# Block scores over all 128 rows of TensorE instead of four 32-row tiles, in a sparse-attention kernel

### What does this kernel compute?

```python
kc, vc = kb.mean(3), vb.mean(3)                      # 256 blocks of 4 tokens
sc = jnp.einsum('bhsd,bhnd->bhsn', q, kc) * scale
pc = msoftmax(sc, cmask)                             # only blocks that ended
oc = jnp.einsum('bhsn,bhnd->bhsd', pc, vc)
top_idx = top_k(where(not_own, pc, -1.0), 1)         # one block besides its own
sk, sv = take(kb, [own, top_idx]), take(vb, [own, top_idx])
sf = jnp.einsum('bhsd,bhskd->bhsk', q, sk) * scale
of = jnp.einsum('bhsk,bhskd->bhsd', msoftmax(sf), sv)
ow = window attention over the token and the one before it
o = g0 * oc + g1 * of + g2 * ow
```

### What was edited?

The four heads' key means are written to the diagonal of a zeroed block matrix (`k_blocks`, 128 rows by 4 heads by 128 keys for a chunk), so that one matmul over all 128 rows and 512 columns gives the scores of four heads for a chunk. Before, each head had its own matmul on 32 rows. The four mask matmuls of 128 columns become one of 512. Scores now lie one chunk to a bank, first halves alternate between two banks, and all score matmuls of the next unit follow the transposes. The evacuation of the key means is four instructions instead of one. Besides, the high and low parts of the second group of heads (`a` = 1) are made first and a unit earlier, so only the first unit of a segment gathers with unsplit keys; and the first segment's own scores move from before the loop to the third unit, with the head normalisation statistics ahead of the first block mean.

```diff
-        k_mean = sb("k_mean", [P, 2, CH, NBLK])
+        k_blocks = sb("k_blocks", [P, CH, HC, NBLK])
...
+                nc.gpsimd.memset(k_blocks[:], 0.0)
...
-        def score(u, h):
-            n = (unit(u)[1] + 1) * P
-            lo = h // 2 * NBLK
-            return ps[:, h % 2, lo:lo + n]
+        def score_banks(u):
+            g = unit(u)[1]
+            return ps[:, 0:G, :] if g else ps[:, u % 2:u % 2 + 1, :]
         def scores(u):
-            n = (unit(u)[1] + 1) * P
-            return ps[:, 0:2, :].rearrange("p b (k x) -> p k b x", k=PAIRS)[:, :, :, 0:n]
+            return score_banks(u).rearrange("p c (h n) -> p h c n", h=HC)
...
         def gathered_whole(u):
-            return u % PER < CH
+            return u % PER == 0
...
+        def halves_made(seg, a):
+            return CH * seg + CH - a
         def low_part(eng, engine, seg, a, ready):
-            eng.wait_ge(high_ready, CH * seg + a + 1)
+            eng.wait_ge(high_ready, halves_made(seg, a))
...
                         elif name == "kc":
-                            if seg >= 2 * G:
-                                act.wait_ge(s_ready, PER * (seg - g - G))
-                            out(key, k_mean[:, seg // G % 2, :, g * P:(g + 1) * P], bank[:, 0:CH * P].rearrange("p (a n) -> p a n", a=CH),
-                                ACT.Copy, scale=1.0 / R)
+                            if seg:
+                                act.wait_ge(s_ready, PER * (seg - g))
+                            for h in range(HC):
+                                rows = slice(h * DH, (h + 1) * DH)
+                                out(key, k_blocks[rows, :, h, g * P:(g + 1) * P],
+                                    bank[rows, 0:CH * P].rearrange("p (a n) -> p a n", a=CH), ACT.Copy,
+                                    last=h == HC - 1, scale=1.0 / R)
...
-                        if now and q in (1, 2):
-                            high(seg, q - 1)
+                        if now and q == 1:
+                            high(seg, 0)
...
                         evacuate_all(s, 3)
+                        if now and q == 0:
+                            high(seg, 1)
...
-                        for h in range(2 * pair, 2 * pair + 2):
-                            rows = slice(h * DH, (h + 1) * DH)
-                            nc.tensor.matmul(score(u, h), qT[rows, a, t * P:(t + 1) * P], k_mean[rows, seg // G % 2, a, 0:n],
-                                             start=True, stop=False)
-                        for h in range(2 * pair, 2 * pair + 2):
-                            last = nc.tensor.matmul(score(u, h)[:, g * P:n], identb[:], maskb[:, 0:P], start=False, stop=True)
-                        last.then_inc(first_pair if pair == 0 else s_ready, 1)
+                        kept = u - 1 if u and (g or unit(u - 1)[1]) else u - 2
+                        if kept >= 0:
+                            pe.wait_ge(exp_ready, HC * (kept + 1))
+                        for c in range(g + 1):
+                            dst = score_banks(u)[:, c, :]
+                            last = nc.tensor.matmul(dst.rearrange("p (h n) -> p h n", h=HC), qT[:, a, t * P:(t + 1) * P],
+                                                    k_blocks[:, a, :, c * P:(c + 1) * P], start=True, stop=c < g)
+                        last = nc.tensor.matmul(dst, identb[:], maskb[:], start=False, stop=True)
+                        last.then_inc(s_ready, 1)
...
                         if now:
-                            if ahead and g == 0:
-                                score_pair(s + 1, 0)
                             for c in range(g + 1):
...
-                                if ahead:
-                                    score_pair(s + 1, c if g else 1)
+                            if ahead:
+                                score_matmuls(s + 1)
...
+                    for k in range(G, GROUPS):
+                        moments(dve, xa, slots_of(k), slots_of(k), R * NORMS.index(("head", k)))
                     block_mean(0)
                     largest(0)
-                    own_scores(0, range(3))
-                    window_max(0, 0)
-                    for k in range(G, GROUPS):
-                        moments(dve, xa, slots_of(k), slots_of(k), R * NORMS.index(("head", k)))
...
-                            if q in (2, 3):
-                                low_part(dve, nc.vector, seg, q - 2, low_ready)
-                            if q == 2 and seg:
+                            if q == 1:
+                                low_part(dve, nc.vector, seg, 1, low_ready)
+                            if q == 2:
                                 own_scores(seg, range(3))
                                 window_max(seg, 0)
+                                low_part(dve, nc.vector, seg, 0, low_ready)
```

More of the change, by code:

```diff
@@ L639, in build @@
         s_ready = sem("s_ready")
-        first_pair = sem("first_pair")
         gates_ready = sem("gates_ready")
@@ L842, in filled @@
             eng.wait_ge(x_full, X_USE[key] + 1)
-        PAIRS = HC // 2
-        def score(u, h):
-            n = (unit(u)[1] + 1) * P
-            lo = h // 2 * NBLK
-            return ps[:, h % 2, lo:lo + n]
+        def score_banks(u):
+            g = unit(u)[1]
+            return ps[:, 0:G, :] if g else ps[:, u % 2:u % 2 + 1, :]
         def scores(u):
-            n = (unit(u)[1] + 1) * P
-            return ps[:, 0:2, :].rearrange("p b (k x) -> p k b x", k=PAIRS)[:, :, :, 0:n]
+            return score_banks(u).rearrange("p c (h n) -> p h c n", h=HC)
         def chunks(buf, u):
@@ L861, in build, with scores_first @@
         CHUNKS_BEFORE = [sum(unit(v)[1] + 1 for v in range(u)) for u in range(UNITS + 1)]
+        def scores_first(u):
+            return unit(u)[1] == 0 and unit(u - 1)[1] == 0
         def max_of(u):
@@ L1102, in exponentials @@
                         for h in range(HC):
-                            nc.scalar.activation(e_tok[:, s % 2, h, 0:n], score(s, h), ACT.Exp,
+                            nc.scalar.activation(e_tok[:, s % 2, h, 0:n].rearrange("p (c n) -> p c n", c=g + 1), scores(s)[:, h], ACT.Exp,
                                                  bias=max_of(s)[:, h:h + 1],
@@ L1266, in project_all, with score_matmuls @@
                             project(key)
-                    def score_pair(u, pair):
+                    def score_matmuls(u):
                         seg, g, r, a, t = unit(u)
[L1272 to L1280, removed]
-                        for h in range(2 * pair, 2 * pair + 2):
-                            rows = slice(h * DH, (h + 1) * DH)
-                            nc.tensor.matmul(score(u, h), qT[rows, a, t * P:(t + 1) * P], k_mean[rows, seg // G % 2, a, 0:n],
-                                             start=True, stop=False)
-                        for h in range(2 * pair, 2 * pair + 2):
-                            last = nc.tensor.matmul(score(u, h)[:, g * P:n], identb[:], maskb[:, 0:P], start=False, stop=True)
-                        last.then_inc(first_pair if pair == 0 else s_ready, 1)
-                    def score_pairs(u):
-                        for pair in range(PAIRS):
-                            score_pair(u, pair)
+                        if r == 0:
+                            evacuated(pe, ("qt", seg, a))
+                            evacuated(pe, ("kc", seg, 0))
+                        kept = u - 1 if u and (g or unit(u - 1)[1]) else u - 2
[7 more added lines that the diff above has]
+                        last.then_inc(s_ready, 1)
                     def gather(u):
@@ L1302, in gather @@
                         else:
-                            pe.wait_ge(low_ready, CH * seg + a + 1)
+                            pe.wait_ge(low_ready, CH * (seg + 1) if u % PER >= CH else halves_made(seg, a))
                         if u:
@@ L1325, in _ @@
                         if place == 0:
-                            score_pairs(0)
+                            score_matmuls(0)
                     for s in range(UNITS + 1):
@@ L1723, in largest @@
                             dve.wait_ge(s_ready, u + 1)
-                            nc.vector.tensor_reduce(max_of(u).rearrange("p (k b) -> p k b", k=PAIRS), scores(u), AX.X, ALU.max, negate=True).then_inc(negmax_ready, 1)
+                            nc.vector.tensor_reduce(max_of(u), scores(u), AX.XY, ALU.max, negate=True).then_inc(negmax_ready, 1)
                     def candidates(u, c):
```

### What does the profiler show before the change?

One profiled execution on the slowest core, in us unless ns is written; L12 is line 12 of the kernel. 1 busy time (PEld: TensorE's weight loads), 2 busy tenths in 40 slices (PEclk: granted clock), 3 DMA queues, 4 the chain that ended last, 5 costly groups with the idle time before them and its releaser, 6 DMA issues.

```text
span 1211.8 us, 22954 instructions; the slowest of 8 cores (1203.8 to 1211.8 us)
## 1 busy us (share of the span) xinstructions
PE 1045.8 (86%) x7652; PEld 739.8 (61%) x7652; DVE 916.8 (76%) x1801; ACT 761.1 (63%) x2365; POOL 651.9 (54%) x1072
## 2 busy tenths in 40 slices
PE   2866589989998999889988998899899988996798
PEld 1634456656676667666765666667566766664566
DVE  2462288888888888878887887888888777788586
ACT  2331477776777677667766767677777665763233
POOL 1211155666657575766758575665757567465210
PEclk9877699998998999899998999899999897997899
DMA  4000000000000000000000000000000000002000
GB/s 120 18 1 18 9 1 10 2 9 2 9 1 10 6 23 2 9 2 9 2 9 2 28 2 9 2 9 1 10 7 4 1 10 1 10 1 71 1 19 18
DMA packets 8034, 14.53 MB, mean 12 GB/s; under 512 B 1208, under 2 KB 3968, under 8 KB 7792
## 3 DMA queue, kind: packets, MB, share of 16 engines
q1 hardware_dynamic: 7920, 13.08, 3.4%
HBM read 6.80 MB, written 2.10 MB: 7 GB/s over the span
## 4 chain that ended last, share of the span: by engine, by line
PE 42%; DVE 29%; ACT 11%; issue 5%; POOL 2%; DMA 1%; DVEq 0%; ACTq 0%; POOLq 0%
PE ps L1317 7%; PE ps L1283 5%; DVE neg_max L1724 5%; DVE o_tok L1796 5%; ACT e_tok L1103 5%; DVE hot L1733 4%; PE ps L1346 4%; PE ps L1248 3%; DVE lg L1747 3%; DVE prod L1741 3%; PE ps L1286 2%; PE ps L1220 2%; PE ps L1361 2%; PE ps L1439 2%; PE ps L1243 2%
## 5 line engine op out<-in xcount | busy, mean ns | idle before, releaser
L1103 ACT ACTIVATE e_tok<-ps,neg_max 128x128 f32<-128x128 f32 (+1 forms) x384 | 157.1, 423 | 136.8 <-DVE neg_max L1724 135.9
L1317 PE MATMUL ps<-kv_part,hot 128*128 128x256 f32 x1280 | 212.2, 309 | 5.3 <-DVE prod L1741 5.3
L1317 PEld LDWEIGHTS ps<-kv_part,hot 128*128 128x128 f32 x1280 | 175.8, 194 | 25.9 <-issue 17.9
L1733 DVE TENSOR_SCALAR hot<-ps,e_top 128x512 bf16<-128x512 f32 x192 | 137.2, 737 | 40.2 <-ACT e_blk L1040 34.5
L1283 PE MATMUL ps<-k_mean,big_a 32*128 32x256 f32 (+1 forms) x1024 | 157.8, 385 | 6.0 <-ACT e_tok L1103 5.4
L971 POOL TENSOR_TENSOR terms<-v_sel,pt 128x512 f32<-128x512 f32 x126 | 143.2, 1201 | 4.9
L1741 DVE TENSOR_TENSOR prod<-ps,qs 128x512 f32<-128x512 f32 x128 | 87.8, 686 | 76.2 <-ACT v_sel L1160 75.8
L1796 DVE TENSOR_REDUCE o_tok<-terms 128x256 f32<-128x1792 f32 (+1 forms) x64 | 141.5, 2211 | 0.5 <-POOL terms L1502 0.4
L1040 ACT ACTIVATE e_blk<-ps 128x512 f32<-128x512 f32 x192 | 116.3, 631 | 28.9 <-PE ps L1346 27.1
L1346 PE MATMUL ps<-const,e_tok 128*128 128x128 f32 x768 | 121.0, 281 | 1.8 <-ACT pv_t L1040 1.2
L1283 PEld LDWEIGHTS ps<-k_mean,big_a 32*128 32x128 f32 x1024 | 79.9, 190 | 57.5 <-issue 44.8
(11 more groups left out here) (239 smaller groups left out, 2330.0 us busy)
## 6 DMA issues: line engine op xcount, KB each, us to landing
kv_prev<-kv SPq DMA_DIRECT2D x16, 254.0 KB
w<-nsa_w SPq DMA_DIRECT2D x1, 1050.0 KB
w<-nsa_w SPq DMA_DIRECT2D x2, 525.0 KB, 3.7
kv<-x SPq DMA_DIRECT2D x2, 512.0 KB, 6.9
x_store<-v_sel SPq DMA_DIRECT2D x2, 512.0 KB, 2.7
own_prod<-moe_w SPq DMA_DIRECT2D x2, 512.0 KB, 4.9
qs<-x_store SPq DMA_DIRECT2D x2, 512.0 KB, 4.7
out<-kv SPq DMA_DIRECT2D x4, 256.0 KB, 2.1
```

What stands on the lines that cost most here:

```text
L1103: nc.scalar.activation(e_tok[:, s % 2, h, 0:n], score(s, h), ACT.Exp, bias=max_of(s)[:, h:h + 1], accum_out=sums[:, t, 0, a * HC + h:a * H ...
L1317: last = nc.tensor.matmul(dst, one, kv_part[:, c, part, a * HC + h, :], start=(c == 0 and part == 0), stop=(c == g and part == PARTS - 1))
L1733: nc.vector.tensor_scalar(hot0[:, c, :], x_bank(("e", u, c)), e_top[:, 0:1], None, ALU.is_ge).then_inc(hot0_ready, 1)
```

### How long did it take before?

| what | value |
|---|---|
| median of 3 runs | 1218.21 us (1216.24 to 1225.24) |
| the profiled execution, its own time | 1213.64 us |
| its span, slowest core | 1211.8 us (the cores: 1203.8 to 1211.8) |
| TensorE matmul busy | 1045.8 us, 86% |
| VectorE busy | 916.8 us, 76% |
| ScalarE busy | 761.1 us, 63% |
| GpSimd busy | 651.9 us, 54% |
| TensorE, VectorE, ScalarE busy from 560 to 620 us (mostly a second half) | 58.00, 49.44, 45.57 of 60 us, clock 1.00 |
| the same from 500 to 560 us (mostly a first half) | 50.92, 48.03, 39.14 of 60 us, clock 0.91 |
| TensorE busy from 110 to 140 us (start of the layers) | 18.19 of 30 us, clock 0.61 |
| first evacuation of `k_mean` on ScalarE | 0.39 us |

### What was predicted before the run?

TensorE was taken to bound second halves, the round of VectorE's maximum, ScalarE's exponentials, gather and products first halves. Terms 19 + 5 − 9 − 7 − 5 = +3 us on 1218 gave 1221 us, range 1203 to 1237.

### Faster or slower?

Run time went up by 2.9%.

The kernel got slower: 1256.91 us (1256.71 to 1258.47, 4 runs) against 1221.72 us before on the same chips, a ratio of 1.0287 with a 95% interval of 1.0224 to 1.0349. The profiled execution took 1258.47 us; its slowest core spans 1256.7 us, against 1211.8 us before.

A forecast was written before the change was run, and what follows sets the result against it.

The forecast's parts named there:

- the gather of each segment's second unit takes split keys, so −7 us: Second unit of eight second halves: cheaper gather matmuls on TensorE, 0.9 us saved in each, −7 us.
- The tiles overlap and the change gives that up, +19 us on the path.: Second-half scores: 1.26 us of overlapping pairs become 1.72 us full-height; +22 us over 64 units, about 19 on the path.
- The 0.1 us that it took off for switching: Second-half scores: perhaps 0.1 us less switching per unit, leaving about 0.35 us more per unit.
- Four pieces on ScalarE and the moved high part, +5 us.: Key blocks written in four pieces, `high` ahead of a unit's first evacuation: some 0.6 us in eight segments, +5 us.
- The start gains 9 us.: Kernel start: moving the first own scores two units on removes TensorE's wait for `hot`, less 1 us for reductions: −9 us.
- Transposes that no longer stand behind a score pair, −5 us.: Where engines other than TensorE bound, and from transposes no longer behind a score pair: −5 us.
- The forecast's own way to the other side: Overlap loss hidden, earlier transposes save 0.2 us in 128 units, start's gain whole: about 1190 us; faster by over 1%, 0.16.

### Why was the prediction wrong?

The forecast was 1221 us, no change, and the measured time is 1256.91 us. The main cause is the order in which the split keys are made: their high parts on ScalarE and low parts on VectorE one unit earlier, the second heads first. The forecast booked this order as a gain. With the order alone undone, the changed kernel took 1209.36 us, 47.6 us less. With the order and the later first own scores put into the kernel before, and nothing else, that kernel took 1276.47 us.

Steps below are the times from one unit's maximum reduction on VectorE to the next one's, units of a segment counted 1 to 8; a first half is a segment with one chunk of keys, a second half one with two.

- **The step that failed: "the gather of each segment's second unit takes split keys, so −7 us", with the price of making the parts earlier put at almost nothing.** TensorE did save: gather matmuls fell from 283.7 to 253.9 us busy. But none of it was on the path of second halves. That gather runs in the step from the fourth to the fifth maximum, where VectorE, busy with the low part and the own scores, came to its products without a wait in the kernel before; with split keys and the low part back in its old place the step took 7.68 us, against 7.30 before (the low part itself 1.76 us, against 1.39). The price was left out but for a guess: the high part stood inside the +5 us of the third point, the low part at nothing. It was paid on the two engines that carry the round of a unit. ScalarE's high part (1.06 us) came to stand ahead of the evacuation that VectorE waits for: 1.1 us in every second half and 0.9 us in every first. VectorE's low part came to stand directly ahead of the products and inside a long GpSimd product, 2.75 us instead of 1.39. With it swapped back, that step of second halves fell by 1.0 us and the next by 1.4; the next has 8.24 us wherever TensorE's clock stayed full and 9.4 to 10.9 us where it fell, behind a wait of TensorE that this delay had lengthened from 1.70 to 2.83 us. Putting the high parts back gave 23.3 us in all, swapping the low part back 17.6 us.
- **"The tiles overlap and the change gives that up, +19 us on the path."** The columns do cost TensorE time: scores and mask went from 157.8 + 74.8 to 196.7 + 50.6 us busy, +14.7 us, and two full-height matmuls took the 1.72 us that the forecast gave them. The 0.1 us that it took off for switching is shown by no run. They cost the path next to nothing: the kernel with new scores and old order has second halves of 457.7 us for seven on core 7, and the kernel before with only the four-piece evacuation has 455.5 us, a difference of 2.2 us. TensorE's 97% busy (58.00 of 60 us) was read as "TensorE bounds". The second halves were bound by the round through ScalarE and VectorE, as their response to 1 us on either engine shows. The Trainium skill, "TensorE: Matmul & The Clock Gate", "Part 3: Packing small matmuls — row/col tiling", says that matmuls on different row groups run concurrently, and gives 3.07 times for four tiles of 32 rows and 512 columns. The trace agrees that tiles overlap, at a smaller size: here two fp32 tiles of 256 columns took 0.63 us, against 0.86 us for the same 512 columns at full height, 1.37 times; with 128 columns a pair took 0.42 us, about half of 0.86, and gained nothing.
- **"Four pieces on ScalarE and the moved high part, +5 us."** The mechanism was right and the size far off. The pieces alone made the kernel before 1.79% slower, about 22 us: 1.28 us each time, in all 16 segments, and not 0.6 us in eight. The high part, told above, comes on top. Second halves were taken to hide both, for the same wrong reason.
- **"The start gains 9 us."** Right, and under-sized: the first segment went from 64.1 to 51.3 us on core 4, and TensorE's wait for the first `hot` from 10.27 to 0.26 us. No run has the later own scores by themselves; the two kernels with only one of the other parts beside them show 54.3 us (new order) and 50.5 us (new scores) for that segment on core 7, against 64.7 before.
- **"Transposes that no longer stand behind a score pair, −5 us."** Gains of the scores were real and larger. In first halves, the new scores with the old order took 392.8 us for seven on core 7, where the kernel with only the four pieces took 409.2: 16 us. About 10 of the 16 us go with TensorE's clock: the step from the sixth to the seventh maximum took 6.00 us in the kernel with only the pieces in the one segment whose clock was 1.00, and 7.7 to 8.3 us in the six with a clock of 0.74 to 0.83; with the new scores it took 5.7 to 6.9 us, with a clock of 0.96 to 1.00 in all seven. What in the new scores keeps the clock up was not tested. The place of the scores among the transposes is not what changed second halves: moving half of them back between the transposes there left 1256.64 us. In first halves it was not tried.
- **The forecast's own way to the other side** was right that the loss of overlap is hidden. Its sum was not: 0.2 us in each of 128 units is 25.6 us, not the 15 us in it, so by its own terms it comes to about 1176 us, not 1190. With the old order the new scores took 1209.36 us.

So the sum on core 7: start −13, new scores about −16 in first halves and +2 in second, pieces +20, order +47, and layers that begin 1 us later: +41 us. That core, which began about like the others before, spans 1247.6 against 1206.1 us, +41.5. These terms come from differences of whole kernels, so the −13 and the +47 hold in the company of the other parts; with the old scores the same order cost more. On single cores the layers began 6 to 10 us later (below).

### What carries over to other kernels?

A busy share near 100% does not say that an engine bounds. Before pricing a saving on it, follow one round and ask which engine's next instruction each wait ends on; then a microsecond anywhere on that round costs a microsecond a round, also on an engine that is 61% busy. Work that is moved earlier "because its inputs are there" goes ahead of something: look at what stood in that slot and who waits for it. And a change of several parts is best taken apart into each part alone and both together: here that showed what the whole hid, the rest worth −8 us and the order +47.

### What had not been expected of the hardware

- **A longer wait of TensorE went with a lower clock behind it.** The wait for `o_tok` (a sum that VectorE makes behind the maximum) between the fifth and the sixth maximum of every second half, and in how many of 64 cases (eight second halves on eight cores) the granted clock fell within the next 10 us: 0.94 us in the kernel with new scores and old order, none; 1.70 us in the kernel before, 1; 1.85 us in the changed kernel with the low part swapped back, 15; 2.83 us in the changed kernel, 52; 2.97 us in the one with the new order and old scores, 59. In that last kernel matmuls ran at a granted clock of 0.50 for over 8 us behind such a wait (336.3 to 344.5 us), and its mean clock over the layers was 0.90, the lowest of all. The length of the wait does not decide it alone: with the same wait the clock fell in one segment and not in another.
- **Some cores of some kernels ran their first projections slowly, and the cause is open.** The same matmuls on core 4, changed kernel and before:

```profile
29.27 1.22 PE L533 MATMUL ps<-hn_head,kv 128*128 128x256 f32 x2
```
```profile
27.18 0.70 PE L532 MATMUL ps<-hn_head,kv 128*128 128x256 f32 x2
```

  On core 7 of the same execution as the first row they took 0.70 us too. The profile reads a granted clock of 1.00 there in both; the ratio of the two durations is that of a pair of 256 columns at a granted clock of 0.50 and 1.00 elsewhere in these traces (1.22 and 0.70 us). The layers' first maximum came at 126.9 us on that core and at 118.5 us on core 7; before, at 116.3 to 118.0 us on all. In the five kernels that zero the block matrix at the start (1.80 us on GpSimd), one to three cores of eight in the profiled execution began 5 to 8 us late so; in the three that do not, none did. The zeroing does not simply hold up the start: a late core's first matmul came at 13.85 us in one kernel and at 16.54 us in another, and those of the kernel before at 13.61 to 15.06 us. Since the slowest core counts, one such core is enough: in the kernel with new scores and old order the late core spans 1209.2 us and the others at most 1202.2.
- **On ScalarE, fewer rows saved nothing.** Four evacuations of 32 rows by 256 took 1.52 us, one of 128 rows by 256 took 0.41 us.
